# Cosine attention: splitting each 128-token piece of the result into high and low parts as it is made, and projecting it one step further on

### What does this kernel compute?

```python
def _L2_attn_ref(x, Wq, bq, Wk, bk, Wv, bv, Wo, bo):     # x: (4, 1024, 128)
    Qp = relu((x @ Wq + bq).reshape(B, T, 16, 64)); Kp = relu((x @ Wk + bk).reshape(B, T, 16, 64))
    V = (x @ Wv + bv).reshape(B, T, 16, 64)
    Qc, Qs, Kc, Ks = Qp * cosw, Qp * sinw, Kp * cosw, Kp * sinw
    def step(carry, inp):                                # a scan over the tokens
        S_cos = S_cos + kc[..., :, None] * v[..., None, :]; S_sin = S_sin + ks_[..., :, None] * v[..., None, :]
        z_cos = z_cos + kc; z_sin = z_sin + ks_
        num = einsum('bhi,bhij->bhj', qc, S_cos) + einsum('bhi,bhij->bhj', qs, S_sin)
        den = maximum(sum(qc * z_cos + qs * z_sin, -1), 1e-06)[..., None]
        return (S_cos, S_sin, z_cos, z_sin), num / den
    return out.reshape(B, T, 1024) @ Wo + bo
```

### What was edited?

The split is made for each chunk: ScalarE copies the 128 columns of chunk s in both halves (128x256 in all) and GpSimd subtracts them, two chunks after the chunk's result, so one split stands in every chunk of the plan. The output projection of step m moves from chunk 1 to chunk 2 of step m + 1 and waits for the split of chunk 4m + 3. VectorE's write of a chunk into Z waits for the split of the same columns one step earlier, not for both halves of the whole step. The last two splits stand at the end of the plan.

```diff
--- before.py
+++ after.py
@@ -1608,6 +1608,7 @@
         xp, wp_ = xp5, wp5
         dens = [ch(w("iotau"), j, 128) for j in range(2)]
         one32 = w("ones")[:, 0:32]
+        part = lambda ap, s: g3(ap, 2)[:, :, 128 * (s % 4):128 * (s % 4) + 128]
         co, ident = w("coss"), w("ident")
         v5 = lambda V_: V_.rearrange("p (c h d) -> p c h d", c=4, h=4)
         k5 = lambda K_: K_.rearrange("p (c h s d) -> p c h s d", c=4, h=4, s=2)
@@ -1639,8 +1640,6 @@
             yield out
 
         def finish(m):
-            yield [("osplit", (m, 0))]
-            yield [("osplit", (m, 1))]
             yield [("oproj", m)]
 
         routing = {}
@@ -1666,23 +1665,24 @@
                 s = 4 * m + c
                 for j in range(3 if c < 2 else 2):
                     take(nx)
-                    if j == 1 and c < 2:
+                    if j == 1 and c == 2:
                         take(nf)
                 if chunk(s) != 7:
                     plan.append(("state", s))
-                if c == 0:
-                    take(nf)
                 if c == 3:
                     rest(nx)
                 if c % 2 == 0 and s + 2 < NS:
                     plan.append(("score", s + 2))
                 plan.append(("out", s))
+                if s >= 2:
+                    plan.append(("osplit", s - 2))
                 if (m, c) in routing:
                     plan.append(routing[m, c])
             rest(nf)
             if its[m][2] == 0:
                 plan.append(("wo", m))
             nf = finish(m)
+        plan += [("osplit", NS - 2), ("osplit", NS - 1)]
         rest(nf)
 
         w_dve = Sig(sem("s5_weights"), [(n, j, k) for n in of(plan, "weights") for j in range(3) for k in ("high", "low")])
@@ -1812,7 +1812,7 @@
                     r.then_inc(*o_pe(a))
                 elif step == "oproj":
                     bank7_free(e, step, a)
-                    e.wait_ge(*t_pool.at((a, 1)))
+                    e.wait_ge(*t_pool.at(4 * a + 3))
                     e.wait_ge(*wo_dve.at((a - a % 2, "low")))
                     for h in range(2):
                         r = mm3(PS[7], (tile(Wo[0], h), tile(Wo[1], h)), (ch(OT[0], h), ch(OT[1], h)), h == 0, h == 1)
@@ -1864,11 +1864,10 @@
                         e.wait_ge(*o_pe.at(before + 1))
                     acopy(Sb[k], Sp[:, 0:260]).then_inc(*s_act(a))
                 elif step == "osplit":
-                    m, k = a
-                    e.wait_ge(*o_out.at(4 * m + 3))
-                    if m:
-                        e.wait_ge(*y_pe.at(m - 1))
-                    acopy(ch(OT[0], k), ch(Z, k)).then_inc(*t_act(a))
+                    e.wait_ge(*o_out.at(a))
+                    if a >= 4:
+                        e.wait_ge(*y_pe.at(a // 4 - 1))
+                    acopy(part(OT[0], a), part(Z, a)).then_inc(*t_act(a))
                 elif step == "centre":
                     e.wait_ge(s_eps, 1)
                     centre_act(e, a, PS[7])
@@ -1925,8 +1924,8 @@
                     nc.vector.reciprocal(den, den).then_inc(*o_rec(a))
                     e.wait_ge(*o_rec.at(a))
                     if m:
-                        e.wait_ge(*t_pool.at((m - 1, 1)))
-                    tt(g3(Z, 2)[:, :, 128 * c:128 * c + 128], g3(po[:, 0:256], 2), den.unsqueeze(1).to_broadcast([128, 2, 128]),
+                        e.wait_ge(*t_pool.at(a - 4))
+                    tt(part(Z, a), g3(po[:, 0:256], 2), den.unsqueeze(1).to_broadcast([128, 2, 128]),
                        ALU.mult).then_inc(*o_out(a))
                 elif step == "oproj":
                     b, g, i = its[a]
@@ -1966,7 +1965,7 @@
                     gtt(ch(Qe, h), ch(Qr, h), ch(CS, i), ALU.mult).then_inc(*q_pool(a))
                 elif step == "osplit":
                     e.wait_ge(*t_act.at(a))
-                    gtt(ch(OT[1], a[1]), ch(Z, a[1]), ch(OT[0], a[1]).bitcast(F32), ALU.subtract).then_inc(*t_pool(a))
+                    gtt(part(OT[1], a), part(Z, a), part(OT[0].bitcast(F32), a), ALU.subtract).then_inc(*t_pool(a))
                 elif step == "send":
                     send_pool(e, *a)
```

### What did one profiled run look like?

How to read it: one execution, slowest core, us unless ns; L and a number is a source line. 1 busy time by engine, 2 the same in 40 slices (tenths; PEclk the granted TensorE clock), 3 DMA queues, 4 the chain that set the end, 5 groups by cost and what they waited for, 6 DMA issues and landing times.

```text
span 2384.1 us, 39834 instructions
## 1 busy us (share of the span) xinstructions
PE 2036.9 (85%) x14598; PEld 1439.3 (60%) x14598; DVE 1596.7 (67%) x3069; ACT 1318.9 (55%) x2822; POOL 1116.3 (47%) x999
## 2 busy tenths in 40 slices
PE   7888777889889989899889748656699999999998
PEld 3465656668678778777778647522255555555565
DVE  6757554577656766666566467539888888879921
ACT  6231222379766656656556334346667767767644
POOL 5000000022034343533543345449989889889932
PEclk9799798999989999999999879876799999999999
DMA  9500000000000000000000022424344444344311
GB/s 352 179 1 0 1 1 1 1 1 1 21 2 2 2 12 2 12 12 2 11 12 2 11 67 75 147 71 132 109 126 133 121 130 130 122 117 139 111 38 38
DMA packets 77177, 145.68 MB, mean 61 GB/s; under 512 B 9432, under 2 KB 31080, under 8 KB 75944
## 3 DMA queue, kind: packets, MB, share of 16 engines
q1 hardware_dynamic: 72600, 133.67, 18.1%
q0 software_dynamic: 4384, 9.46, 1.2%
HBM read 130.91 MB, written 31.65 MB: 68 GB/s over the span
## 4 chain that ended last, share of the span: by engine, by line
PE 54%; issue 13%; DVE 12%; POOL 12%; ACT 6%; another core or an unknown queue 1%; POOLq 1%; DMA 1%; SPq 0%; DVEq 0%; ACTq 0%
PE ps L209 50%; POOL TMP L233 8%; PE ps L216 4%; ACT TMP L224 3%; DVE ps L2851 2%; POOL TMPr L233 2%; DVE TMP L229 2%; DVE TMP L232 1%; DVE TMPr L229 1%; ACT TMP L225 1%; DVE SM L1183 1%; POOLq L258 1%; POOL XT L233 1%; DVE XK L229 0%
## 5 line engine op out<-in xcount | busy, mean ns | idle before, releaser
L224 ACT ACTIVATE TMP<-ps,W 128x512 f32<-128x512 f32 (+2 forms) x912 | 542.7, 624 | 394.3 <-DVE TMP L229 197.7
L209 PE MATMUL ps<-TMP,W 128*32 128x128 f32 (+3 forms) x1968 | 534.1, 444 | 52.1 <-POOL TMP L233 17.8
L209 PE MATMUL ps<-TMP 128*32 128x128 f32 (+5 forms) x7170 | 471.6, 287 | 19.8 <-issue 11.4
L233 POOL TENSOR_TENSOR TMP<-TMP 128x512 f32<-128x512 f32 (+2 forms) x312 | 378.1, 1223 | 160.2 <-ACT TMP L224 101.2
L209 PEld LDWEIGHTS ps<-TMP 128*32 128x32 f32 (+4 forms) x7170 | 387.2, 140 | 75.2 <-issue 29.7
L209 PEld LDWEIGHTS ps<-TMP,W 128*32 128x32 f32 (+2 forms) x1968 | 211.5, 153 | 216.0 <-issue 127.8
L233 POOL TENSOR_TENSOR TMP<-TMP,W 128x512 f32<-128x512 f32 x256 | 315.7, 1255 | 11.3 <-DVE ps L2851 10.8
L209 PE MATMUL ps<-TMPr 128*128 128x512 f32 (+4 forms) x1032 | 270.1, 407 | 57.0 <-POOL TMPr L233 24.9
L209 PE MATMUL ps<-TMPr,Wr 128*128 128x512 f32 x768 | 302.4, 506 | 7.2 <-ACT TMP L224 7.2
L233 POOL TENSOR_TENSOR TMPr<-TMP,TMPr 128x512 fp32r<-128x512 f32 x72 | 91.5, 1273 | 378.8 <-ACT TMPr L227 378.8
L209 PEld LDWEIGHTS ps<-TMPr 128*128 128x128 f32 (+2 forms) x1032 | 191.5, 198 | 115.7 <-issue 59.0
(11 more groups left out here) (241 smaller groups left out, 2938.3 us busy)
## 6 DMA issues: line engine op xcount, KB each, us to landing
W<-rows SPq DMA_DIRECT2D x224, 256.0 KB, 3.6
sorted<-pad SPq DMA_DIRECT2D x8, 2304.0 KB
XK<-gates SPq DMA_DIRECT2D x64, 256.0 KB, 3.7
TMP<-rows SPq DMA_DIRECT2D x32, 256.0 KB, 3.5
TMP<-sorted SPq DMA_DIRECT2D x72, 72.0 KB
W<-wp SPq DMA_DIRECT2D x1, 4124.0 KB
TMP<-results SPq DMA_DIRECT2D x16, 256.0 KB, 4.2
W<-wp SPq DMA_DIRECT2D x1, 3072.0 KB, 26.4
```

Of the source, the lines that this page charges most:

```text
L209: return nc.tensor.matmul(out, lhsT, rhs, start=start, stop=stop, **k)
L224: return nc.scalar.activation(out, x, f, bias=bias, scale=scale)
L233: gtt = lambda o, a, b, op: nc.gpsimd.tensor_tensor(o, a, b, op)
```

### How fast was the old version?

| | before |
|---|---|
| time, median of 3 runs | 2379.14 us (2377.82 to 2381.45) |
| profiled execution: time / span | 2385.93 us / 2384.1 us |
| mean granted TensorE clock | 0.918 of full speed |
| TensorE matmul busy | 2036.9 us (85%) |
| VectorE busy | 1596.7 us (67%) |
| ScalarE busy | 1318.9 us (55%) |
| GpSimd busy | 1116.3 us (47%) |

### What was expected?

TensorE was taken as the busiest engine, its largest named wait the output projection's for GpSimd's low part. Of 23 us, 7 stay in DMA steps and 3 at the end, saving 13 us: 2366 us, range 2353 to 2378.

### Faster or slower?

Change in run time: +0.67%.

| | before | changed |
|---|---|---|
| time, median | 2379.17 us (2373.69 to 2381.45, 10 runs) | 2392.79 us (2390.13 to 2406.47, 9 runs) |
| profiled execution: time / span | 2385.93 / 2384.1 us | 2390.42 / 2388.6 us |

The ratio is 1.0067, with a 95% interval of 1.0051 to 1.0082: the change made the kernel slower by 0.7%, which is 13.6 us between the medians and some 16 us by the ratio. The forecast was 2366 us, faster.

The account below looks back on a forecast made before the run.

Parts of the forecast that it names:

- That the old wait is removable: TensorE's output projection waits for GpSimd's low part, about 23 us over all 32 steps; most of these waits go.
- That the projection, one chunk later, would find the last piece ready: Last quarter's split, behind three query products, ready at about 1081.4 us; TensorE reaches the projection at about 1081 to 1083.
- TensorE's arrival: TensorE, with the projection's 1.63 us taken out ahead, reaches the moved projection at about 1081 to 1083 us.
- its removed copy: Less of ScalarE's copying ahead of the query products would make the last quarter ready rather earlier than about 1081.4 us.
- Two smaller terms: Waits left before projections: 1.2 us in each of six indirect-DMA steps, 7 us in all; some 2.7 us at stage end.
- The rival: Last split, queued behind query products, late every step by 1.1 us; 35 us replace 23: 2391 us. Slower by over 0.2%: 0.11.
- That splitting by pieces costs nothing: ScalarE's and GpSimd's work grows by under 0.5 us a step, off the path.

### Why was the prediction wrong?

**Main cause of the outcome.** The changed kernel is slower because the last piece of each step is split behind work that does not need to come first. In the plan its split stands after the query projections, so on GpSimd, which takes its instructions in order, the subtraction waits for three query products (4.0 us), and in the six steps with indirect DMAs for two of these as well. TensorE reaches the projection 1.3 us too early in a plain step and 2.8 to 4.1 us in those six. Its gaps before the projections grew from 24.7 to 55.2 us. With that one split put ahead of the queries and all else kept, the kernel took 2325.0 us instead of 2392.8 us, and these gaps were 4.6 us. That is more than the change lost, since two further things, told below, lie between the two kernels: slow matmuls behind the long waits, and time that the change had won elsewhere. The Trainium skill ("PSUM — Partial Sum Buffer", "Engine vs sequencer instructions") calls GpSimd's queue strictly first in, first out, and the traces agree: the piece's high part was ready at 731.03 us, and the subtraction started at 731.51 us, when the products were done.

**That the old wait is removable: right.** The forecast read a wait of some 23 us for GpSimd's low part in the kernel before. With the projection alone moved one chunk on, the waits before the projections fell from 24.7 to 5.2 us, and with the split in pieces alone to 5.1 us.

**That the projection, one chunk later, would find the last piece ready: wrong, and this is the step that failed.** The forecast saw that the piece would stand behind the query products, and set its readiness at 5.8 us after the start of the last query projection (1075.57 to 1081.4 us in the trace of the kernel before); it came after 5.8 us (726.42 to 732.23 us in the changed kernel's). The mis-sized term was TensorE's arrival, given as 1081 to 1083, 5.4 to 7.4 us after that start. It came after 4.6 us (726.42 to 731.04). The kernel before had it, in the very step that the forecast read:

```profile
1075.57 0.96 PE L209 MATMUL ps<-Wr 128*128 128x512 f32 x3
...
1081.39 0.60 PE L209 MATMUL ps<-Wr 128*128 128x256 f32 x3
```

These are the last query projection and the second value projection, and between them lay the output projection's 1.63 us and its wait of 0.25 us. The second ended at 1081.99, 6.4 us after the start of the first; with the 1.63 us and the 0.25 us taken out 4.5 us are left. With the arrival at 4.5 instead of 5.4 to 7.4 us the comparison turns round, and all but one of the steps wait. That ScalarE would be done earlier by its removed copy did not help either: its last four activations waited for TensorE's own query matmuls (0.79 us idle before them). Two smaller terms were short as well: the six steps with indirect DMAs waited 19.7 us together where 7 us were forecast, and the end of the stage 3.9 us where 2.7 us were.

**The rival was the right mechanism.** It said that the last piece is late in every step, by 1.1 us, and gave 35 us of waits in place of the 23 us, and 2391 us; only 0.11 was put on any slower kernel. Measured: 1.3 us in 24 steps, 55 us of waits in all, and 2392.8 us. That its time came out within 2 us was luck: it put the six steps with indirect DMAs at 1.1 us each like the others (2.8 to 4.1 us measured), left out the slow matmuls behind these waits, and left out what the change gave back there.

**What gave time back: not in the forecast.** Before, the three pairs of indirect DMAs in chunks 1 to 3 of six steps left GpSimd back to back. TensorE's small matmuls came only in groups of a few with gaps of up to 0.8 us, and in five of the six the granted clock fell behind that; such stretches took 25.0 to 27.7 us where their neighbours took 20.2 to 21.8 us. With a piece to split in each chunk, the pairs stood 3.1 to 6.1 us apart and the gaps there fell from 19.2 to 2.9 us. Some 18 us of slow matmuls went too: TensorE was busy 134.7 us in these stretches before, and 116.5 us with the pieces once the six long waits were removed as well. Spacing the pairs alone, in the kernel before, brought 14 us (2366.7 against 2381.0 us), though it made the waits before the projections 9.5 us longer. What in such a row holds TensorE up is not shown.

**Why the move of the projection alone brought only 3.6 us (2372.4 against 2376.0 us).** It took 19.5 us of waits away, but 11 us of other gaps came in their place. Of these 9.0 us are nine waits, mostly 0.85 or 1.4 us long, for ScalarE's copy of the state, which stands behind the two 128x512 copies and six activations. The two copies take 1.24 us; with pieces in their place they take 0.71 us, no such wait is left, and a plain pair of steps takes 36.9 us instead of 37.7 us. The six stretches with the DMAs in a row stayed as slow as they were (157.7 us against 154.8 us).

**What a wait costs beyond itself: not in the forecast.** The sum took each wait at its length. Behind the waits of 2.8 to 4.1 us, though not behind those of 1.3 us, the granted clock fell to about half for the next microseconds: 0.55 over seven of them behind a wait of 2.9 us, with 62 matmuls made, against 1.00 and 93 matmuls with the wait removed. Removing these six waits alone took 35 us off (2357.7 against 2392.8 us): 19.1 us of gaps and 15.7 us of busy time.

**That splitting by pieces costs nothing: right.** With the pieces and the projection in its old place the kernel took 2322.6 us against 2376.0, though GpSimd was busy 15 us longer in the stage. Both parts of the change are thus good or harmless; the place of the last split behind the query projections is what lost.

### What carries over to other kernels?

When every engine walks one list, a piece of work for a slow helper engine belongs in it as soon as its input is ready, ahead of what only a later step needs; splitting work finer gains nothing while the last piece stands at the back of the queue. When a consumer is moved later, compute its new arrival from the trace with the moved work itself taken out, and compare it with the helper's queue, product by product. Price a wait of a few microseconds on TensorE with the slow matmuls behind it, and look at what a helper engine does back to back, since it can hold up an engine that waits for nothing. And compare the granted clock as well as the busy time: two equal busy times can hide slow matmuls in different places.

### What did the runs show of the hardware?

- Six indirect DMAs issued back to back from GpSimd (about 1 us each, 0.3 us apart) slowed TensorE's issue of small matmuls to some five in 1.4 us at a granted clock of 1.00, against 56 in 3.1 us otherwise; the profile shows nothing that it waited for. The six stretches that hold them took 154.8 us. With the same DMAs issued in pairs 1.7 to 3.6 us apart (in the last stretch two of the pairs stayed together) they took 142.4 us, and 119.8 us in the kernel with the pieces and the last split ahead, where these pairs stand 0.9 and about 2.8 us apart.
- The granted clock fell to half behind each of six waits of 2.8 to 4.1 us in an otherwise busy stage. Without them it stayed full through 24 waits of 1.2 to 1.3 us, one every 20 us or so. Of six waits of 2.4 to 2.5 us, in the kernel before and in the one with the pairs spaced, it fell behind four and stayed full behind two.
- GpSimd's subtraction took 1.27 us for 128x512 and 0.73 us for 128x256, two rows of 128 columns each, so two halves take 0.19 us more than the whole (2 x 0.73 - 1.27).
